# Causal mask of an attention's diagonal blocks: products with mask tiles, or 43 further operand rows

### What does this kernel compute?

```python
# x: (4, 1024, 128), 16 heads of 8; the attention of the second layer
q = (x @ Wq + bq).reshape(Bb, Tt, H, hd).transpose(0, 2, 1, 3)
k = (x @ Wk + bk).reshape(Bb, Tt, H, hd).transpose(0, 2, 1, 3)
v = (x @ Wv + bv).reshape(Bb, Tt, H, hd).transpose(0, 2, 1, 3)
attn = jnp.einsum('bhqd,bhkd->bhqk', q, k) / jnp.sqrt(jnp.asarray(hd, x.dtype))
alibi = -slopes[None, :, None, None] * (Tt - 1 - jnp.arange(Tt, dtype=x.dtype))[None, None, None, :]
attn = attn + alibi
causal = jnp.tril(jnp.ones((Tt, Tt), dtype=bool))[None, None, :, :]
attn = jnp.where(causal, attn, jnp.finfo(x.dtype).min)
p = jax.nn.softmax(attn, axis=-1)
out = jnp.einsum('bhqk,bhkd->bqhd', p, v).reshape(Bb, Tt, C)
return out @ Wo + bo
```

### What does the change do?

The two mask tiles, the identity in bfloat16 and the products with them are gone. Rows 78 to 120 of the queries' and keys' operands hold constants, loaded once into each of the three buffers, whose product is a large negative number where a key comes after its query inside a block, and 0 elsewhere. A block on the diagonal is now a product of its own over 121 rows; the other columns of the same product stay at 75 or 78 rows. Since the 121 rows hold the three rows of the maximum too, these are loaded as zeros for each step before the maxima are computed.

```diff
@@ -48,7 +48,9 @@
 PROD = 3 * 3 * HD
 ALIBI_AT, MAX_AT = PROD, PROD + 3
 ROWS_MAX, ROWS_ALL = PROD + 3, PROD + 6
-MASKED = -1.0e30
+MASK_GROUP = 3
+MASK_ROWS = -(-P // MASK_GROUP)
+ROWS_DIAGONAL = ROWS_ALL + MASK_ROWS
 SCORE_SCALE = float(1 / np.sqrt(np.float32(HD)))
 
 
...
@@ -1020,12 +1022,13 @@
         return Step(self.n + by, b % BUFS, self.used + b // BUFS)
 
 
-LOADS = 5 * 16
+LOADS = 6 * 16
 
 
 def emit_load_alibi(sp, G, I, s):
 
-    sp.dma_start(G.ka[s.buf][ALIBI_AT:ALIBI_AT + 6].rearrange("r h n -> r (h n)"), I["c_alibi"][s.n]).then_inc(G.here[s.buf], 16)
+    sp.dma_start(G.ka[s.buf][ALIBI_AT:ALIBI_AT + 6].rearrange("r h n -> r (h n)"), I["c_alibi"][s.n, 0:6, :]).then_inc(G.here[s.buf], 16)
+    sp.dma_start(G.qa[s.buf][MAX_AT:MAX_AT + 3].rearrange("r h n -> r (h n)"), I["c_alibi"][s.n, 6:9, :]).then_inc(G.here[s.buf], 16)
 
 
 def emit_load(sp, G, I, s):
...
@@ -1736,16 +1739,15 @@
         qa = G.qa = [in_room[0] if b == EARLIEST_FREE else M.sb(f"qa{b}", [P, GH, SEQ], bf16) for b in range(BUFS)]
         ka = G.ka = [in_room[1] if b == EARLIEST_FREE else M.sb(f"ka{b}", [P, GH, SEQ], bf16) for b in range(BUFS)]
         here = G.here = [M.sem(f"operands_here{b}") for b in range(BUFS)]
-        ones_here = M.sem("ones_here")
+        ones_here, mask_rows_here = M.sem("ones_here"), M.sem("mask_rows_here")
         probs = [M.sb(f"probs{b}", [P, GH, HALF]) for b in range(PRING)]
         outT = [M.sb(f"outT{c}", [P, HALF]) for c in range(2)]
         v_wide = [M.sb(f"v_wide{b}", [P, TB, GH, WIDTH]) for b in range(BUFS)]
         maxima, neg_max = M.sb("maxima", [P, 2, GH, TB]), M.sb("neg_max", [P, TB * GH])
         max_parts, max_rest = M.sb("max_parts", [TB * GH, 3, P], bf16), M.sb("max_rest", [TB * GH, P])
         recips = [M.sb(f"recip{c}", [P, 4, GH, 2]) for c in range(2)]
-        ident_b, mask_q, mask_k = M.sb("ident_b", [P, P], bf16), M.sb("mask_q", [P, P], bf16), M.sb("mask_k", [P, P], bf16)
         max_here = [M.sem(f"max_rows_here{b}") for b in range(BUFS)]
-        preset, masks, blanked = M.sem("preset"), M.sem("masks"), M.sem("v_blanked")
+        preset, blanked = M.sem("preset"), M.sem("v_blanked")
         scores, exps, pv = M.sem("scores"), M.sem("exps"), M.sem("pv")
         small, small_read, out_read, split = M.sem("small"), M.sem("small_read"), M.sem("out_read"), M.sem("split")
         order_sem, rows_done, neg_done = M.sem("order"), M.sem("rows_done"), M.sem("neg_done")
...
@@ -1780,6 +1782,10 @@
                                  I["c_alibi"][0, 3:6, :]).then_inc(ones_here, 16)
                 for n in range(2):
                     emit_load_alibi(sp, G, I, Step(n, n, 0))
+                for b in range(BUFS):
+                    for side, operand in enumerate((qa[b], ka[b])):
+                        sp.dma_start(operand[ROWS_ALL:ROWS_DIAGONAL].rearrange("r h n -> r (h n)"),
+                                     I["c_mask"][side]).then_inc(mask_rows_here, 16)
                 for j in range(3):
                     sp.wait_ge(Q.part_done[0], j + 1)
                     emit_load_direct(sp, G, Q, 0, j)
...
@@ -1831,18 +1837,7 @@
 
                 for t in range(TB):
                     gather(0, t)
-                pool.memset(ident_b[:], 0.0).then_inc(preset, 1)
-                pool.memset(mask_q[:], 0.0).then_inc(preset, 1)
-                pool.memset(mask_k[:], 0.0).then_inc(preset, 1)
                 pool.memset(maxima[:], -3.0e38).then_inc(preset, 1)
-                pool.wait_ge(preset, 4)
-                pool.affine_select(out=ident_b[:], in_=ident_b[:], compare_op=ALU.not_equal, fill=1.0,
-                                   base=0, pattern=[[-1, P]], channel_multiplier=1).then_inc(masks, 1)
-
-                pool.affine_select(out=mask_q[:], in_=mask_q[:], compare_op=ALU.is_ge, fill=MASKED,
-                                   base=0, pattern=[[-1, P]], channel_multiplier=1).then_inc(masks, 1)
-                pool.affine_select(out=mask_k[:], in_=mask_k[:], compare_op=ALU.is_ge, fill=MASKED,
-                                   base=0, pattern=[[1, P]], channel_multiplier=-1).then_inc(masks, 1)
                 for start in (S.start0, S.start):
                     pool.iota(start[:], pattern=[[REGION, E1]], base=0, channel_multiplier=0,
                               allow_small_or_imprecise_dtypes=True).then_inc(S.start_set, 1)
...
@@ -1905,7 +1900,7 @@
                 pe.wait_ge(S.weights, 11 * 16)
                 for kind, c in QKV_UNITS:
                     emit_side_tensor(pe, S, Q, (kind, 0, c))
-                pe.wait_ge(masks, 3)
+                pe.wait_ge(mask_rows_here, 2 * BUFS * 16)
                 pe.wait_ge(ones_here, BUFS * 16)
                 pe.wait_ge(rows_done, 1)
 
...
@@ -1929,14 +1924,18 @@
                         if u == MAX_UNITS[0]:
                             t = s.next(ahead) if ahead else s
                             pe.wait_ge(here[b], loads_until(t))
+                        diagonal = seg * HALF + width == (qt + 1) * P
+                        plain = width - P if diagonal else width
                         for h in range(heads):
-                            mm = pe.matmul(bank[:, h * width:(h + 1) * width], qa[b][0:ROWS_MAX, h0 + h, qt * P:(qt + 1) * P],
-                                           ka[b][0:ROWS_MAX, h0 + h, seg * HALF:seg * HALF + width],
-                                           start=(h == 0), stop=True, skip_group_check=True)
-                        if seg * HALF + width == (qt + 1) * P:
-                            for h in range(heads):
-                                mm = pe.matmul(bank[:, (h + 1) * width - P:(h + 1) * width], ident_b[:], mask_q[:],
-                                               start=False, stop=True, skip_group_check=True)
+                            if plain:
+                                mm = pe.matmul(bank[:, h * width:h * width + plain], qa[b][0:ROWS_MAX, h0 + h, qt * P:(qt + 1) * P],
+                                               ka[b][0:ROWS_MAX, h0 + h, seg * HALF:seg * HALF + plain],
+                                               start=(h == 0), stop=True, skip_group_check=True)
+                            if diagonal:
+                                mm = pe.matmul(bank[:, h * width + plain:(h + 1) * width],
+                                               qa[b][0:ROWS_DIAGONAL, h0 + h, qt * P:(qt + 1) * P],
+                                               ka[b][0:ROWS_DIAGONAL, h0 + h, qt * P:(qt + 1) * P],
+                                               start=(h == 0 and plain == 0), stop=True, skip_group_check=True)
                     mm.then_inc(small, 1)
 
                 def emit_scores(s, k, pair):
...
@@ -1946,11 +1945,14 @@
                         pe.wait_ge(exps, s.n * (2 * SLOTS) + 2 * k + pair - 1)
                     for h in (2 * pair, 2 * pair + 1):
                         out = B[h][:, 0:(c + 1) * HALF - q0]
-                        mm = pe.matmul(out, ka[s.buf][0:ROWS_ALL, h, j * P:(j + 1) * P],
-                                       qa[s.buf][0:ROWS_ALL, h, q0:(c + 1) * HALF], start=True, stop=True,
-                                       skip_group_check=True)
-                        if q0 == j * P:
-                            mm = pe.matmul(out[:, 0:P], ident_b[:], mask_k[:], start=False, stop=True,
+                        plain = q0 + P if q0 == j * P else q0
+                        if plain < (c + 1) * HALF:
+                            mm = pe.matmul(out[:, plain - q0:], ka[s.buf][0:ROWS_ALL, h, j * P:(j + 1) * P],
+                                           qa[s.buf][0:ROWS_ALL, h, plain:(c + 1) * HALF], start=True, stop=True,
+                                           skip_group_check=True)
+                        if plain > q0:
+                            mm = pe.matmul(out[:, 0:P], ka[s.buf][0:ROWS_DIAGONAL, h, j * P:(j + 1) * P],
+                                           qa[s.buf][0:ROWS_DIAGONAL, h, q0:plain], start=(plain == (c + 1) * HALF), stop=True,
                                            skip_group_check=True)
                     mm.then_inc(scores, 1)
 
...
@@ -2701,8 +2702,18 @@
         parts.append(value.astype(bfloat))
         value = value - parts[-1].astype(np.float32)
     rows = np.stack(parts, 1).reshape(HEADS // GH, GH, 3, SEQ).transpose(0, 2, 1, 3).reshape(HEADS // GH, 3, GH * SEQ)
-    rows = np.concatenate([rows, np.ones_like(rows)], 1)
+    rows = np.concatenate([rows, np.ones_like(rows), np.zeros_like(rows)], 1)
     return np.tile(rows, (BATCH, 1, 1))
+
+
+def mask_rows():
+
+    group, place = np.arange(P) // MASK_GROUP, np.arange(P) % MASK_GROUP
+    row = np.arange(MASK_ROWS)[:, None]
+    step = lambda n: np.exp2(46.0 * n - 69.0)
+    of_key = np.where(group == row, step(place), np.where(group > row, step(MASK_GROUP), 0.0))
+    of_query = np.where(group == row, -np.exp2(-28.0) / step(place), 0.0)
+    return np.tile(np.stack([of_query, of_key]), (1, 1, GH * TB)).astype(mybir.dt.np(bf16))
 
 
```

(5 more changed lines are left out.)

### Where does the old version spend its time?

One profiled execution on the slowest core, in us unless ns is written; L12 is line 12 of the kernel. 1 busy time (PEld: TensorE's weight loads), 2 busy tenths in 40 slices (PEclk: granted clock), 3 DMA queues, 4 the chain that ended last, 5 costly groups with the idle time before them and its releaser, 6 DMA issues. The chain is left out here.

```text
span 1330.9 us, 20848 instructions
## 1 busy us (share of the span) xinstructions
PE 1063.6 (80%) x7039; PEld 636.5 (48%) x7039; DVE 842.4 (63%) x2172; ACT 528.5 (40%) x832; POOL 472.8 (36%) x468
## 2 busy tenths in 40 slices
PE   5762139923799899989999998898876798988995
PEld 4652127711244344444445443443355687876553
DVE  4776740032867887676986878878227744567565
ACT  1440005413056456646556655464642122322133
POOL 3110037146315310460015430242443520774775
PEclk9995559966579999998989999999868799999997
DMA  3224004322212211221122311353143465663223
GB/s 111 80 69 133 1 20 133 94 52 69 87 44 78 73 39 39 42 77 38 39 63 66 100 47 61 80 155 114 49 144 98 124 171 143 179 178 95 51 52 85
DMA packets 111909, 112.19 MB, mean 84 GB/s; under 512 B 17446, under 2 KB 95014, under 8 KB 108774
## 3 DMA queue, kind: packets, MB, share of 16 engines
q1 hardware_dynamic: 74054, 72.00, 18.9%
q0 software_dynamic: 12048, 25.71, 7.1%
q10 hardware_dynamic: 25704, 13.18, 3.5%
HBM read 65.22 MB, written 41.94 MB: 81 GB/s over the span
## 5 line engine op out<-in xcount | busy, mean ns | idle before, releaser
L2119 DVE TENSOR_REDUCE maxima<-psum 128x1 f32<-128x512 f32 (+4 forms) x624 | 390.8, 644 | 119.8 <-PE psum L1938 64.6
L2056 ACT ACTIVATE probs<-psum 128x1024 f32<-128x1024 f32 (+3 forms) x384 | 300.7, 809 | 286.2 <-PE psum L1953 223.5
L1933 PE MATMUL psum<-ka,qa 75*128 75x512 bf16 (+3 forms) x528 | 168.1, 351 | 22.9 <-DVE maxima L2119 13.6
L1966 PE MATMUL psum<-probs,v_wide 128*32 128x512 f32 (+3 forms) x1536 | 169.4, 514 | 0.0
L114 POOL DMA_INDIRECT f_got<-expert_out,dense x128 | 128.0, 1000 | 105.6 <-DMA expert_out<-g_y 51.7
L1426 POOL DMA_INDIRECT sorted<-x_rows,to_row x76 | 74.8, 985 | 214.1 <-ACT probs L2056 114.1
L1949 PE MATMUL psum<-qa,ka 78*128 78x512 bf16 (+3 forms) x528 | 145.3, 339 | 3.9 <-DMA qa<-max_parts 2.3
L2451 ACT ACTIVATE g_silu<-psum 128x512 f32<-128x512 f32 x80 | 47.7, 597 | 215.3 <-PE psum L2362 141.3
L2362 PE MATMUL psum<-w_gu,g_xT 128*128 x384 | 106.1, 424 | 28.3 <-DVE g_h L2507 26.3
L1362 POOL DMA_INDIRECT w_gu<-expert_out,to_row x64 | 65.0, 1016 | 162.4 <-ACT probs L2056 103.1
L1933 PEld LDWEIGHTS psum<-ka,qa 75*128 75x128 bf16 x528 | 47.3, 100 | 127.3 <-DVE maxima L2119 99.8
(11 more groups left out here) (326 smaller groups left out, 1713.5 us busy)
## 6 DMA issues: line engine op xcount, KB each, us to landing
g_rows<-sorted SPq DMA_DIRECT2D x192, 64.0 KB
expert_out<-g_y ACTq DMA_DIRECT2D x48, 256.0 KB, 2.5
qa<-q_steps SPq DMA_DIRECT2D x30, 192.0 KB
ka<-k_steps SPq DMA_DIRECT2D x10, 576.0 KB
w<-in_W SPq DMA_DIRECT2D x16, 256.0 KB, 3.0
w_gu<-in_gu SPq DMA_DIRECT2D x4, 1024.0 KB, 10.7
sorted<-blank SPq DMA_DIRECT2D x64, 64.0 KB, 1.9
q_steps<-w_gu SPq DMA_DIRECT2D x12, 256.0 KB
```

The costliest lines, as they stand in the source:

```text
L1933: mm = pe.matmul(bank[:, h * width:(h + 1) * width], qa[b][0:ROWS_MAX, h0 + h, qt * P:(qt + 1) * P], ka[b][0:ROWS_MAX, h0 + h, seg * HALF: ...
L1966: mm = pe.matmul(B[OUT][32 * h:32 * (h + 1), q0 - c * HALF:HALF], v_wide[s.buf][:, j, h, PAD * (1 - c):PAD * (1 - c) + 32], probs[k % PRIN ...
L2056: act.activation(probs[k % PRING][:, 2 * pair:2 * pair + 2, 0:w], PS[:, 2 * pair:2 * pair + 2, 0:w], ACT.Exp).then_inc(exps, 1)
L2119: dve.tensor_reduce(maxima[:, seg, h0:h0 + heads, qt], bank[:, 0:heads * width].rearrange("p (h k) -> p h k", h=heads), AX.X, ALU.max).the ...
```

### How long did it take before?

| | before |
|---|---|
| time, median of 3 runs | 1337.69 us (1333.55 to 1340.44) |
| profiled execution: its own time, its span | 1332.63 us, 1330.9 us |
| busy in the span: TensorE products, weight loads | 1063.6 us (80%), 636.5 us (48%) |
| busy in the span: VectorE, ScalarE, GpSimd | 842.4 us, 528.5 us, 472.8 us |
| mean granted clock of TensorE | 0.885 |
| TensorE products in the program | 7039 |

### What was expected?

TensorE was taken to set the attention stage's pace, VectorE not far behind. Of about 60 us removed from TensorE, 37 us were counted as gain and the added loads as nothing, giving 1300 us, range 1278 to 1328.

### Faster or slower?

The kernel now needs 1.8% more time.

| | before | after |
|---|---|---|
| time, median of 10 runs each | 1336.4 us (1330.98 to 1345.18) | 1360.86 us (1352.99 to 1370.11) |
| ratio, 95% interval | | 1.0182 (1.015 to 1.0214) |
| profiled execution: its own time, its span | 1332.63 us, 1330.9 us | 1356.01 us, 1354.3 us |
| TensorE busy, products in the program | 1063.6 us, 7039 | 1022.1 us, 6783 |

A forecast was written before the change was run, and what follows sets the result against it.

The forecast's parts named there:

- The added loads cost 0 to 5 us: Six mask-row loads (2.1 MB) and one small load a step, queued ahead of later loads: charged 0 to 5 us, taken as nothing.
- TensorE is relieved of 60 us, 60% of it is gained: Attention stage: 1024 mask products at 0.06 us removed, about 60 us of TensorE; about 60% gained, 37 us, the rest waits.
- The strongest way to slower is the clock: Attention: gaps waiting for VectorE drop clock to 0.85, stretching 500 us TensorE work by 75 us; about 1353 us; slower 0.06.

### Why was the prediction wrong: the loads of the mask rows?

The prediction was a gain of 37 us, to 1300 us; measured were 24 us of loss, 1360.86 us.

**"The added loads cost 0 to 5 us": this step failed, and it is the cause of the loss.** The six loads of 43 rows (2.1 MB) were charged almost nothing because they stand on SyncE's queue ahead of loads that it issued only at 319.22 us in the kernel before. That they would have landed by then was assumed, with no rate behind it. One DMA engine drained them, at 25 GB/s (0.50 MB in 20 us with 6.0% of 16 engines' time), from 285.3 to about 379.5 us. SyncE stood 28.60 us at one issue, and the loads of the first queries landed behind them in the queue, so that TensorE's first score product started at 383.14 us instead of 334.91 us. These loads alone, put on the kernel before, made it 45 us slower (1378.79 against 1333.95 us, ratio 1.0344). With the same bytes cut into loads of 32 and 11 rows at the same place, the changed kernel took 1327.88 us instead of 1360.86 us; with these issued behind the first gathers as well, 1322.97 us.

**"TensorE is relieved of 60 us, 60% of it is gained": the direction was right, the size was not.** The prediction took 1024 mask products of 0.06 us each off TensorE and counted on 37 us of that. The price of a product is nearly borne out: a step of the attention with no mask product at all has 3.30 us less of TensorE's busy time, 0.05 us for each of its 64 products. The split into plain and diagonal columns is as good as free: at full granted clock that step takes 36.98 us with the change and 36.90 us without any mask product. But of the 64 x 0.06 = 3.8 us that the prediction took from such a step only 1.45 us come off its length (38.43 to 36.98 us), 38% and not 60%. TensorE's busy time fell by 3.04 us in it; the 1.59 us that did not come off became idle time (0.74 to 2.33 us). Which partner sets the step then, VectorE with its maxima (30.1 of 36.98 us busy) or ScalarE with its exponentials (24.4 us), was not told apart. With the loads out of the way the products are worth about 1% (1322.97 against 1334.9 us, ratio 0.9877; 12 to 16 us), not 37 us.

**"The strongest way to slower is the clock": it took a part, but did not decide.** The prediction feared that gaps would lower the granted clock to 0.85 and end near 1353 us. The clock did fall, from a mean of 0.93 to 0.91 over the attention with the change, some 22 us more at the lower level (1.2 GHz instead of 2.4). By an estimate of 0.25 to 0.37 us lost for each of these it cost 6 to 8 us, about the difference between 16 x 1.45 = 23 us of shorter steps and the 16.5 us by which the attention became shorter. It shows in single steps: the third of the 16, at a granted clock of 0.78 instead of 0.95, took 37.97 us with the change and 34.88 us before, although it had fewer products. With all mask products removed the mean fell to 0.86 and the whole gain was gone (1334.87 us, ratio 0.9992). That the gaps cause the lower clock is not shown: it is inferred from these kernels, no run filled the gaps to test it, and the mean also differed between executions with the same products (0.91 and 0.88). The loss itself came by a way that the prediction had priced at nothing.

### What carries over to other kernels?

A load that is "early enough" needs a rate, not only an early place: before charging it nothing, look at how many rows its outermost dimension has, and at the queue's share of the 16 engines (6.0% is one engine). Here 43 rows in one load cost 45 us, the same rows as 32 and 11 only some 7 us, by slowing the gathers beside them. The Trainium skill ("DMA: Bandwidth & Descriptors", section "Why a DMA increments its semaphore by 16 and not by 1") has the rule: the largest number of engines, at most 16, that divides the outermost dimension on both sides. This case bore it out, with 0.96 of an engine for 43 rows. And time taken from an engine that is 95% busy can come back only in part when others are not far behind: here about half of it became idle time, and some more went with a lower granted clock.

### What did the runs show of the hardware that was not expected?

- A copy of 43 rows of 8 KB ran on one DMA engine at 25 GB/s, and the loads issued behind it on the same queue waited for it: nine direct loads took SyncE 44.47 us instead of 9.53 us. As 32 and 11 rows the same bytes kept 12.6 engines busy, but moved at 98 GB/s, four times the rate and not 13 times.
- Less work on TensorE came with a lower mean granted clock over the same stage: 0.93 with 4414 products in the trace, 0.91 with 4158 (0.88 in a longer execution with as many), 0.86 with 3390. Without 1024 products the stage took 630.9 us against 633.3 us.
